# Macaron block in fp32: one block transpose per attention unit, four copies behind it, and another order of each engine's work

**Trace summary.** The page is one execution under the profiler, slowest core; times in us unless marked ns, Lnnn a source line. Parts: engine busy times, 40 slices in busy tenths (PEclk is TensorE's granted clock), DMA queues, the critical chain, the costliest instruction groups (busy, mean ns, idle before and its releaser), DMA issues.

```text
span 737.7 us, 12810 instructions
## 1 busy us (share of the span) xinstructions
PE 644.2 (87%) x2920; PEld 416.8 (57%) x2920; DVE 632.6 (86%) x1767; ACT 481.0 (65%) x872; POOL 228.2 (31%) x254
## 2 busy tenths in 40 slices
PE   1799936998998998999999999989989988996997
PEld 0599824655555555555555555555555543446996
DVE  7677767999999999999999999999999994376776
ACT  2333415887888888878878888878888875123332
POOL 6100003344444435443444443434444341000000
PEclk9999958899999999999999999999999999998999
DMA  7000016545556545565554655445565440000000
GB/s 225 14 1 2 0 32 139 144 128 121 140 132 162 131 100 149 120 160 121 131 133 116 157 131 146 128 115 140 132 162 130 102 115 0 1 0 1 16 14 28
DMA packets 60308, 72.29 MB, mean 98 GB/s; under 512 B 7680, under 2 KB 31488, under 8 KB 60288
## 3 DMA queue, kind: packets, MB, share of 16 engines
q1 hardware_dynamic: 57632, 70.81, 38.2%
q10 hardware_dynamic: 2656, 1.25, 0.7%
HBM read 4.40 MB, written 1.05 MB: 7 GB/s over the span
## 4 chain that ended last, share of the span: by engine, by line
DVE 57%; PE 24%; issue 14%; ACT 2%; DVEq 1%; DMA 1%; SPq 0%; ACTq 0%
DVE bmax L744 20%; DVE oT L794 8%; DVE bsum L736 6%; PE psB L904 6%; DVE st L778 5%; PE psY L904 3%; DVE st L779 3%; PE psA L1106 3%; PE psA L869 2%; PE psA L871 2%; PE psA L870 2%; DVE st L753 2%; DVE ctile L784 2%; DVE st L783 2%; DVE nm L748 1%
## 5 line engine op out<-in xcount | busy, mean ns | idle before, releaser
L345 POOL TENSOR_TENSOR half<-e_sb 128x512 f32<-128x512 f32 x128 | 163.6, 1278 | 206.7 <-ACT e_sb L444 200.2
L444 ACT ACTIVATE e_sb<-psA,nm 128x512 f32<-128x512 f32 x256 | 162.1, 685 | 8.6 <-DVE nm L748 5.0
L744 DVE TENSOR_REDUCE bmax<-psA 128x16 f32<-128x1024 f32 x128 | 154.3, 1205 | 3.6 <-PE psA L982 2.6
L455 ACT ACTIVATE pT<-psB 128x512 f32<-128x512 f32 x256 | 139.0, 597 | 3.7 <-PE psB L1000 3.7
L1000 PE MATMUL psB<-q_lc,k_hb 81*128 81x512 f32 x256 | 91.5, 439 | 37.0 <-ACT q_lc L500 36.8
L961 PE MATMUL psY<-pT,v_st 128*64 128x512 f32 x512 | 123.8, 605 | 0.0
L991 PE MATMUL psB<-q_hh,k_hl 128*128 128x512 f32 x256 | 95.3, 412 | 1.7 <-ACT pT L455 1.7
L1000 PEld LDWEIGHTS psB<-q_lc,k_hb 81*128 81x128 f32 x256 | 41.4, 191 | 91.3 <-ACT q_lc L500 64.5
L415 ACT ACTIVATE e_sb<-psA 128x512 f32<-128x512 f32 x72 | 42.6, 598 | 74.5 <-PE psA L871 72.1
L500 ACT ACTIVATE q_lc<-oT 17x512 fp32r<-17x512 f32 x64 | 40.0, 626 | 76.9 <-DVE oT L794 76.8
L977 PE MATMUL psA<-k_hl,q_hh 128*128 128x512 f32 x256 | 81.7, 400 | 4.9 <-DMA k_hl<-qk_pair 2.2
(11 more groups left out here) (130 smaller groups left out, 971.7 us busy)
## 6 DMA issues: line engine op xcount, KB each, us to landing
q_hh<-qk_pair SPq DMA_DIRECT2D x128, 128.0 KB, 2.3
k_hl<-qk_pair SPq DMA_DIRECT2D x128, 128.0 KB, 2.3
q_lc<-qk_pair SPq DMA_DIRECT2D x64, 128.0 KB, 2.3
k_hb<-qk_pair SPq DMA_DIRECT2D x64, 128.0 KB, 2.3
v_st<-v_next SPq DMA_DIRECT2D x32, 256.0 KB, 2.6
xs_hi<-xT_hi SPq DMA_DIRECT2D x15, 256.0 KB, 2.3
xs_lo<-xT_lo SPq DMA_DIRECT2D x15, 256.0 KB, 2.4
x<-in_L_attn_x SPq DMA_DIRECT2D x4, 256.0 KB, 3.9
```

Source lines behind the costliest of these rows:

```text
L345: pool.tensor_tensor(hv, ev[:, :, 0:BLK // 2], ev[:, :, BLK // 2:BLK], ALU.add)\
L444: ins = nc.scalar.activation(e_sb[:, g, (q % 2) * S:(q % 2 + 1) * S], psA[:, q, :], ACT.Exp, bias=nm[:, k % 2, q:q + 1])
L455: nc.scalar.activation(pTs[u_k][:, k, :], psB[k % 2][:, :], ACT.Exp)\
L744: step(V.tensor_reduce(bmax_n[:, g * 2 * NBLK:(g + 1) * 2 * NBLK], psA[:, 2 * g:2 * g + 2, :].rearrange("p t (j k) -> p (t j) k", k=BLK), ...
```

**Starting point.**

| | before |
|---|---|
| median of 3 runs | 740.54 us (740.34 to 740.72) |
| profiled execution, its time | 739.53 us |
| its span in the trace | 737.7 us |
| PE busy | 644.2 us (87%) |
| DVE busy | 632.6 us (86%) |
| ACT busy | 481.0 us (65%) |
| POOL busy | 228.2 us (31%) |
| mean granted TensorE clock | 0.974 |

**Reference program.**

```python
def ffn(x):                      # x: 2048 tokens x 128; 8 experts, 2 chosen, and a shared one
    probs = softmax(x @ router_w)
    topw, topi = top_k(probs, 2)
    combine = zeros(n, 8).at[arange(n)[:, None], topi].add(topw)
    h = silu(einsum('nd,edf->nef', x, w1))
    routed = einsum('ne,ned->nd', combine, einsum('nef,efd->ned', h, w2))
    gate, up = split(x @ shared_gate_up)
    shared = sigmoid(x @ shared_gate_w) * ((silu(gate) * up) @ shared_down)
    return routed + shared

def attn(x):                     # B 4, S 512, 16 heads of 64; blocks of 64 keys
    q, k, v = heads(x @ Wq), heads(x @ Wk), heads(x @ Wv)
    for kj, vj in blocks_of_64(k, v):            # o = 0, m = -inf, l = 0 at the start
        s = q @ kj.T * 64 ** -0.5
        m_new = maximum(m, s.max(-1))
        p = exp(s - m_new)
        alpha = exp(m - m_new)
        l_new = alpha * l + p.sum(-1)
        o = (alpha * o + p @ vj) / l_new         # divided in every step, not only at the end
        m, l = m_new, l_new
    return heads_back(o) @ Wo

x = x + 0.5 * ffn(layernorm(x))
x = x + attn(layernorm(x))
x = x + 0.5 * ffn(layernorm(x))
```

**Change tried.** Before, the transposes of a unit were four VectorE instructions, each reading 32 partitions of ctile and writing a strided part of a 32-partition tile that holds the rows of all 512 queries side by side; one ScalarE copy of 17x512 brought them to q_lc. Now one VectorE transpose works on all 128 partitions and turns each 32x32 block in its place, so the rows of query group a lie on partitions 32a to 32a+16, and four ScalarE copies of 17x128, one for each group, gather them into q_lc with a strided output. The two buffers ctT grow from 32x512 to 128x128 each. The lists of steps of ACT, DVE and PE for a pair of units are put in another order; POOL's and SP's stay. The diff in full:

```diff
--- before.py
+++ after.py
@@ -76,8 +76,7 @@
         w_raw = oT[:, 0:NH * F]
         router_raw = oT[:, 2048:2048 + P]
         block_raw = oT[HD:CR, 8192:8192 + S]
-        ctT = [oT[HD + n * SUB:HD + (n + 1) * SUB, (B * PAIRS - 1) * S:B * PAIRS * S]
-               for n in range(2)]
+        ctT = [oT[:, (B * PAIRS - 1) * S + n * P:(B * PAIRS - 1) * S + (n + 1) * P] for n in range(2)]
         xs_hi = sb("xs_hi", [D, S], fp32r)
         xs_lo = sb("xs_lo", [D, S], fp32r)
         w_hi = sb("w_hi", [D, 2, P], fp32r)
@@ -497,28 +496,31 @@
                     if is_unit(m):
                         act.wait_ge(c_s, m + 1)
                         past(act, sT_ps, QT * (m - NU + 1))
-                        nc.scalar.activation(q_lc[(s + k) % NU][HD:CR, :], ctT[k % 2][0:CR - HD, :],
-                                             ACT.Copy)\
-                            .then_inc(cT_s, 1)
-
+                        to = q_lc[(s + k) % NU][HD:CR, :].rearrange("r (t a i) -> r a t i", t=QT, i=SUB)
+                        for a in range(P // SUB):
+                            rows = slice(a * SUB, a * SUB + CR - HD)
+                            ins = nc.scalar.activation(
+                                to[:, a], ctT[k % 2][rows, :].rearrange("r (t i) -> r t i", i=SUB), ACT.Copy)
+                        ins.then_inc(cT_s, 1)
+
+                logs(1)
                 weighted(0, 0)
+                exps(2, 0)
                 weighted(0, 1)
-                exps(2, 0)
-                logs(1)
+                weighted(0, 2)
                 q_hi()
                 exps(2, 1)
-                last_output()
-                weighted(0, 2)
-                weighted(0, 3)
                 c_rows(1)
                 k_hi()
+                weighted(0, 3)
                 weighted(1, 0)
+                last_output()
                 weighted(1, 1)
                 exps(3, 0)
                 logs(2)
+                exps(3, 1)
                 weighted(1, 2)
                 weighted(1, 3)
-                exps(3, 1)
                 c_rows(2)
                 v_part()
 
@@ -786,13 +788,12 @@
 
                 def rows(k):
 
+
                     m = unit(i, s + k)
                     if is_unit(m):
                         past(dve, cT_s, m - 1)
-                        to = ctT[k % 2].rearrange("r (t a i) -> r a t i", t=QT, i=SUB)
-                        for a in range(P // SUB):
-                            ins = V.transpose(to[:, a], ctile[a * SUB:(a + 1) * SUB, :, :])
-                        ins.then_inc(c_s, 1)
+                        V.transpose(ctT[k % 2], ctile[:, :, :].rearrange("p t j -> p (t j)"))\
+                            .then_inc(c_s, 1)
 
                 def q_lo():
                     if is_pair(p):
@@ -807,20 +808,20 @@
                         V.tensor_tensor(qk_pair[:, 3, :].bitcast(fp32r), psM[:, :], qk_pair[:, 2, :],
                                         ALU.subtract).then_inc(k_lo_s, 1)
 
+                prefix_maxima(1)
                 sums(1, 0)
-                prefix_maxima(1)
+                differences(1)
+                sums(1, 1)
+                running_sums(1)
                 maxima(2, 0)
-                sums(1, 1)
-                differences(1)
-                running_sums(1)
+                weights(1)
                 maxima(2, 1)
-                weights(1)
+                rows(1)
                 q_lo()
-                prefix_maxima(2)
-                rows(1)
+                sums(2, 0)
                 maxima(3, 0)
                 k_lo()
-                sums(2, 0)
+                prefix_maxima(2)
                 sums(2, 1)
                 differences(2)
                 running_sums(2)
@@ -1051,31 +1052,31 @@
                                         wv_hi[:, :], wv_lo[:, :])
                         ins.then_inc(v_ps, 1)
 
+                scores(2, 0)
                 scoresT(0, 0)
-                scores(2, 0)
                 scoresT(0, 1)
+                scores(2, 1)
                 add_c(0, 0)
+                last_products()
+                scoresT(0, 2)
                 add_c(0, 1)
-                scores(2, 1)
+                add_c(0, 2)
                 project_q()
-                scoresT(0, 2)
                 scoresT(0, 3)
-                last_products()
-                add_c(0, 2)
+                scores(3, 0)
                 add_c(0, 3)
-                scores(3, 0)
+                scoresT(1, 0)
                 project_k()
-                scoresT(1, 0)
+                scores(3, 1)
+                add_c(1, 0)
                 scoresT(1, 1)
-                add_c(1, 0)
                 add_c(1, 1)
-                scores(3, 1)
                 scoresT(1, 2)
                 project_v()
+                add_c(1, 2)
                 scoresT(1, 3)
-                add_c(1, 2)
+                first_products()
                 add_c(1, 3)
-                first_products()
 
             def turn_others():
```

**After the run.** The kernel now needs 2.3% more time.

| | before | after |
|---|---|---|
| median, timed side by side | 740.63 us | 758.75 us |
| ratio, 95% interval | | 1.0232 (1.0191 to 1.0273): slower, by about 2% |
| span of the profiled execution | 737.7 us | 757.4 us |
| PE, DVE, ACT busy | 644.2, 632.6, 481.0 us | 652.9, 612.2, 515.9 us |
| first to last transpose start | 126.5 to 618.4 us | 127.8 to 633.4 us |

The span grew by 19.7 us: 1.3 us before the first transpose, 13.7 us from the first to the last transpose, 6.1 us between the last transpose and the matmuls with Wo, and 1.4 us came back behind them. In the loop the steps for one pair of units grew from 15.68 to 16.20 us (31 pairs, from 126.5 to 612.5 us before and from 127.8 to 630.0 us after), which is 16 us; the last half pair behind them was 2.5 us shorter.

A forecast was written before the change was run, and what follows sets the result against it. VectorE bounded attention; after the change ScalarE would, at 14.6 us of work and 15.1 to 15.3 us a pair. Saving 0.65 us on each of 32 pairs, 21 us, gave 719 us, range 707 to 734.

The forecast's parts named there:

- That VectorE set the pace: Attention before the change: VectorE is the limit, busy 430.4 of 450 us, 96%, against 373.2 of ScalarE's.
- one transpose over 128 partitions takes what one over 32 does: VectorE's transposes: same free size, same time, so three of four 305 ns transposes go from each unit, 1.83 us a pair.
- The strongest way named to the other side: VectorE's transpose: time goes by 16 blocks instead of 4, 1.2 us, kernel about 755 us; chance of slower overall 0.09.
- The price of the four copies: ScalarE's copies to q_lc: four of 128 columns take 1.35 us instead of one of 626 ns, 1.5 us more a pair.
- 14.6 was forecast: ScalarE's work for a pair of units after the change: 14.6 us, making it the new limit, TensorE close below.
- 0.65 was forecast: Attention loop: 0.65 us less for each of 32 pairs of units, 21 us in all.
- 15.83 us: Attention loop before the change: one step for a pair of units recurs after 384.99 - 369.16 = 15.83 us.
- 15.1 to 15.3 us: Attention loop after the change: time of a pair of units with ScalarE 95 to 97% busy.
- most of ScalarE's wait for the transposes goes: ScalarE in attention: most of its 76.8 us wait, 2.4 us a pair, goes; 1.27 us or more of exponential precedes each copy.
- the ffn stages stay as they are: Stages outside attention: no change in their time, so the whole gain comes from the pairs of units.

**Why the prediction was wrong.**

Forecast were 719 us and a faster kernel; the change took 758.75 us, 1.0232 times the time before. The cause is the new lists of steps, not the new transpose. With the transpose and the four copies alone the kernel took 721.15 us; the lists added 37.6 us to that, and some 26 us of these come from VectorE operations that GpSimd's adds hold up on the chain that sets the time.

**That VectorE set the pace, and that one transpose over 128 partitions takes what one over 32 does: right.** 311 ns against 304 ns, and VectorE's busy time in 450 us of attention fell from 430.4 to 398.8 us. The Trainium skill, VectorE: DVE Perf Modes, section "The three transpose paths", gives 311 ns for 128x128 in bf16 and says that only 32x32 blocks are turned; the fp32 trace here agrees. The strongest way named to the other side, a transpose that takes four times as long, did not happen; that the 755 us given for it lie near the measured time is chance.

**The price of the four copies, 1.35 us: nearly right.** They took 1.26 us. When only the transpose and the copies were changed, ScalarE was busy 422.8 of 450 us, 14.1 us a pair where 14.6 was forecast, and TensorE 430.1; which of the two was then the limit is not shown. The steps for a pair took 14.96 us instead of 15.68, 0.72 us less where 0.65 was forecast. (The forecast started from 15.83 us, read from one pair; the mean is 15.68, so its 15.1 to 15.3 us are a little too long.) That the 719 us forecast for the whole change lie 2 us from the time of this half of it is partly luck: it counted on the new lists to take the waits away, and in this kernel the waits went without them.

**That the new lists put an exponential of ScalarE between the last block maximum and each copy, so that most of ScalarE's wait for the transposes goes: wrong, and this is the step that failed.** In 450 us of attention that wait was 72.0 us before. The transpose and the copies alone, with the old lists, brought it to 15.8 us; with the new lists it was 39.7 us. The steps for a pair grew by 0.52 us instead of falling by 0.65. The prediction looked at what ScalarE would do between the last block maximum and the copies, and let each VectorE operation keep its length. It did not look at what GpSimd would be doing then. The new ScalarE list puts both exponentials of the fourth unit of a pair around the logarithm, so GpSimd adds for 2.57 us without a break just when VectorE wants the subtraction and the scan of the corrections. They took 1.15 and 1.30 us instead of 0.19 and 0.22 us, 2.0 us more, on the chain logarithm, corrections, transpose, copies, correction matmul. In the same 450 us the mean of the scan rose from 337 to 753 ns, and that of the subtraction, which was partly held before too, from 600 to 679 ns.

Two measurements show that this is the hold and not a coincidence. With GpSimd's adds cut to an eighth, and the lists new, the kernel took 717.95 us; but shorter adds also hand over their sums sooner. With the adds whole and the five operations of the corrections replaced by ones that read one operand from SBUF, it took 720.05 us, and the five ran at 183 to 188 ns beside a running add. The Trainium skill, SBUF — State Buffer, section "Who interferes with whom", says that a VectorE instruction with two SBUF inputs contends with a GpSimd instruction that reads SBUF, that the pair of ports they share is an exclusive lock, and that a reduce never contends on trn2. The traces here agree: the held operations shown end 0.04 to 0.09 us behind the add, and the reduces were not held.

**The size.** Of the 37.6 us that the lists cost, 26 us go with the hold: without holds on the corrections the same lists cost 11.4 us (720.05 against 708.70 us; the intervals of the two ratios, 0.966 to 0.981 and 0.951 to 0.963, do not meet, but leave that rest uncertain by some 8 us). What this rest is, is not settled. In 450 us of attention of the first of these two kernels ScalarE waited 15.9 us for row maxima from VectorE and TensorE 19.2 us for ScalarE's weighted exponentials, against 0.5 and 1.6 us with the old lists; the scan of the maxima was still held (a mean of 693 against 535 ns). No run separates these. It is also not shown which list alone does the harm: putting one exponential of ScalarE's list back freed the scan (224 ns) and the kernel still took 764.55 us, as VectorE then waited 37 us for GpSimd and ScalarE 30 us for TensorE.

**That the ffn stages stay as they are: right to 1.4 us; the end of attention was left out.** From the last transpose to the matmuls with Wo, which stand behind the loop, it took 14.7 us instead of 8.6. The windows of that stretch, before and after (the number behind the busy times is the granted clock):

```profile
618.40:627.00 8.60, 7.48 (x29) 2.72 (x27) 0.34 (x2) 4.37 (x8) 0.00 (x0) 1.00 0.00 0
```

```profile
633.40:648.10 14.70, 13.42 (x36) 4.38 (x32) 0.31 (x1) 5.78 (x12) 0.00 (x0) 0.69 0.00 1
```

TensorE's granted clock was 1.00 before and 0.69 after, and at its lowest 0.51, from 642 to 646 us, which is the lower of its two levels, 1.2 GHz. TensorE was busy 3.4 us from 626 to 630 us, at 1.00, and 2.3 us from 630 to 634 us, where the clock was 0.79; before, about as far ahead of the end of the loop, it was busy 3.8 and 3.1 us (610 to 618 us). What lowered the clock is not shown. The new lists are not needed for it: the kernel with the new transpose and the old lists took 11.7 us there at 0.85, and with one-operand corrections 14.5 us at 0.67. So 3.0 of the 37.6 us lie in this stretch.

**What to carry to other kernels.**

An operation's length from the trace belongs to what its neighbour was doing. Where VectorE and GpSimd both work from SBUF, list which VectorE operations read two SBUF operands, compare their longest cases with their shortest (here the subtraction ran from 185 to 925 ns before and from 184 to 1157 ns after, and its median of 194 ns after hid it), and check after every reordering which of them stand under a GpSimd operation and whether they are on the chain. When a change has a new data path and a new order, time them apart: here the first was worth 20 us and the second cost 38.

**What the runs showed of the hardware that was not expected.**

A VectorE operation of 0.2 us took up to 1.3 us beside a GpSimd add of 1.28 us. It ended 0.04 to 0.09 us after the add's end, and two adds back to back caught two operations in a row. In the same stretches reduces and block transposes passed at full speed. GpSimd's adds themselves kept 1278 to 1280 ns in the kernels before and after. The hold falls on whichever operation with two SBUF operands then stands under the add: with the new lists and the old transposes on the one behind the scan, and on the scan of the maxima, 1.27 us, when the corrections were freed.
